# Two mixtures of experts ahead of two attention layers: expert weights prepared during the dense mixture, 32 matmuls in a routed tile, shares carried in the rows

## The chip, the cores and the metric

The kernel runs on one core of a Trainium2 chip. The metric is the device time of one execution in microseconds (us). Engines are named as in the profile: PE (TensorE matmul), PEld (TensorE weight load), DVE (VectorE), ACT (ScalarE), POOL (GpSimd), SP (SyncE); SPq, ACTq and POOLq are DMA transfers that these engines issue. PSUM is TensorE's result memory (eight banks of 128x512 fp32 here), SBUF the working memory.

## What is computed

x holds 32 samples of 128 tokens of 128 features, 4096 tokens in all.

```python
# dense mixture (L0_cond): all 8 experts and a shared one, F = 512
g = einsum('bsd,edf->ebsf', h, Wg); u = einsum('bsd,edf->ebsf', h, Wu)
expert_outs = einsum('ebsf,efd->ebsd', silu(g) * u, Wd)
z = (1 - sg) * einsum('be,ebsd->bsd', gating_probs, expert_outs) + sg * shared
# routed mixture (L0_ffn): each token goes to 2 of 8 experts, F = 448
probs = softmax(z @ gate_w.T); top_v, top_i = top_k(probs, 2); top_v /= sum(top_v)
y = sum over the token's two experts of top_v * ((silu(z @ w1[e].T) * (z @ w3[e].T)) @ w2[e].T)
x = x + y
# condition (L1_cond): W[cat] per sample, then two layers of local attention and a gated FFN (L1_ffn)
x = x + L1_ffn(x @ W[cat_ids] + b[cat_ids])
```

## The kernel before

Tokens are worked on in eight tiles of 512, features on the 128 partitions (`xT`, `zT`). Two programs follow each other, with a barrier between: `mixtures` (L89) and `inner_layers` (L926). In the mixtures every matmul keeps nearly the precision of fp32 by splitting both operands into a high part (rounded to fp32r) and a low part (the rest): a product is hi·hi, hi·lo and lo·hi, three matmuls (`gate_up` L386, `down` L401).

**Dense mixture.** The 9 experts' weights are staged once for each group of tiles (`GROUPS`, three groups: 27 staged sets). Each pair of a staged set and a tile is a turn (72 in all), four chunks of 128 hidden features, 36 matmuls of 512 columns. Per chunk ACT forms silu (L553) and rounds the product (L560), DVE multiplies (L674) and forms the low part (L681); per turn DVE weighs the result (L688) and POOL adds it into `zT` (L315, L318). SP loads the next staged set into one of two `stage` slots; `split(w)` on POOL forms the set's high part (L296) and low part (L298) in one of two slots, after the last turn of set w−2. A tile of x is transposed by PE (L411, in chunk 1 of its turn), copied by DVE (L695), rounded by ACT (L564), and its low part formed by DVE from two SBUF buffers (L699).

**Routing.** When a batch of tiles (`BATCHES`) is complete, PE forms the router's logits, DVE picks two experts a token and counts, and places each token's row in a table sorted by expert; POOL scatters the rows, with their number behind the 128 features, into `slot_rows` in DRAM: 64 indirect DMAs (L328), 16 of them after the last turn. The raw weights of the 8 routed experts are loaded after the dense mixture, transposed by PE (L456, L459) and copied to `wbig` by ACT (L579, L580) and DVE (L807).

**Routed tiles.** 23 tiles of 512 rows, each with one expert's weights, in four chunks of 112 hidden features: again 36 matmuls, and four transposes each for the rows coming in (L507) and going out (L514). ACT rounds the tile's weights into `whi` (`cast` L616, three pieces); POOL forms their low part into `wlo` (`split_low` L308, two subtractions; `whi` and `wlo` have three slots). The loop on POOL (L368 to L373) writes the rows of tile i−1 to `y_rows` with four indirect DMAs (`scatter_y` L336) and then prepares the weights of tile i+2:

```python
        for i in range(NTILES):
            if i:
                scatter_y(i - 1)
            if i + 2 < NTILES:
                ...
                split_low(i + 2)
```

DVE copies the rows of tile i−1 from PSUM (`copy_rows` L871) in chunk 3 of tile i, so that `scatter_y(i-1)` begins about when tile i ends.

**Mixing.** At the end of the mixtures ACT loads each token's two result rows (L663), DVE weighs them by the shares and adds (L905, L906, L908), PE transposes (L543), DVE adds to `xT` (L910), tile after tile. SP meanwhile loads the layers' weights and, one matrix a sample, 32 matrices of the condition (L284).

**Inner layers.** SP loads small constants (L1040 to L1052), DVE builds tables from them (L1446 on), PE applies the condition (L1237), DVE adds its bias (L1466), and the first projection of the first layer is L1116.

## Time and profile before

| | us |
|---|---|
| three runs | 1753.44, 1758.15, 1758.56; median 1758.15 |
| the profiled execution, its own time | 1760.88 |
| its span, first to last instruction | 1759.0 |
| PE busy | 1575.7 (90% of the span) |
| DVE, ACT, POOL busy | 1285.8, 1068.0, 923.2 |

The mean TensorE clock that was granted in the span is 0.955 of full speed. PE has the largest share of busy time, but the span is a sequence of stages that differ in what they wait for, so the shares of the whole say little; the rows below go by stage. In a timeline row the bracket gives the idle time of the engine before the instruction and, behind the arrow, the engine and operation that ended it ("issue" where the profile shows nothing that it waited for). In a row for a window the number behind x counts instructions, and the last three columns are the granted TensorE clock, the busy share of the DMA engines and GB/s.

### The profile page before, as it was taken

The numbers are of one execution on the slowest core, as the hardware profiler recorded it, in microseconds if no ns is written. First come the engines' busy times: TensorE is split into PE (matmuls) and PEld (weight loads), VectorE is DVE, ScalarE is ACT, GpSimd is POOL, SyncE is SP. The second block draws the span as 40 slices with busy tenths as digits, with TensorE's granted clock in tenths as the row PEclk, the third lists the DMA queues.
The fourth block names the chain that finished last, engine by engine and source line by source line (L and its number), as shares of the span: only waits on it lengthen the run. The fifth ranks groups of instructions, "written<-read, shape, count | busy, mean of one in ns | idle before, by whom it ended". The sixth has DMA issues, their size and how long they took to land. (4 is left out here: it accounts for less than half of the span.)

```text
span 1759.0 us, 27364 instructions
## 1 busy us (share of the span) xinstructions
PE 1575.7 (90%) x8315; PEld 1163.5 (66%) x8315; DVE 1285.8 (73%) x1912; ACT 1068.0 (61%) x2566; POOL 923.2 (52%) x543
## 2 busy tenths in 40 slices
PE   4999899998999986999982589999879699999788
PEld 3887788886887874777761457777624367777533
DVE  4777777777777755677764499999753699999643
ACT  3555455554555543777760289989742498998542
POOL 3332323383334755577761388888400688888201
PEclk9999999998999997999995799999999899999999
DMA  6123121021011115122135000000100000000001
GB/s 211 66 106 114 60 113 37 19 72 38 19 37 55 54 50 142 32 59 58 57 124 142 17 19 30 30 36 30 37 1 0 12 24 36 30 33 33 25 6 42
DMA packets 86813, 92.53 MB, mean 53 GB/s; under 512 B 11034, under 2 KB 67204, under 8 KB 85444
## 3 DMA queue, kind: packets, MB, share of 16 engines
q1 hardware_dynamic: 73284, 76.98, 13.5%
q0 software_dynamic: 4992, 10.27, 1.8%
q10 hardware_dynamic: 8448, 4.20, 0.9%
q8 instruction: 44, 0.72, 0.2%
q14 instruction: 45, 0.37, 0.1%
HBM read 45.11 MB, written 29.53 MB: 42 GB/s over the span
## 5 line engine op out<-in xcount | busy, mean ns | idle before, releaser
L560 ACT ACTIVATE hh<-ps 128x512 fp32r<-128x512 f32 (+1 forms) x380 | 226.9, 597 | 286.4 <-DVE ps L674 286.4
L681 DVE TENSOR_TENSOR hl<-ps,hh 128x512 fp32r<-128x512 f32 (+1 forms) x380 | 262.6, 691 | 180.5 <-ACT hh L560 173.4
L386 PE MATMUL ps<-xh,whi 128*128 128x512 f32 (+1 forms) x760 | 310.1, 408 | 41.6 <-DVE hl L681 16.8
L386 PE MATMUL ps<-xh,wlo 128*128 128x512 f32 (+1 forms) x760 | 301.3, 397 | 0.0
L386 PE MATMUL ps<-xl,whi 128*128 128x512 f32 (+1 forms) x760 | 301.3, 396 | 0.0
L674 DVE TENSOR_TENSOR ps<-s_buf,ps 128x512 f32<-128x512 f32 (+1 forms) x380 | 263.4, 693 | 50.2 <-PE ps L386 45.7
L553 ACT ACTIVATE s_buf<-ps 128x512 f32<-128x512 f32 (+1 forms) x380 | 227.1, 598 | 43.4 <-PE ps L386 41.3
L318 POOL TENSOR_TENSOR zT<-zT,m_buf 128x512 f32<-128x512 f32 x64 | 82.8, 1293 | 308.2 <-DVE m_buf L688 308.0
L1082 POOL TENSOR_TENSOR rot<-t 128x1024 f32<-128x1024 f32 x64 | 151.3, 2363 | 158.2 <-DVE t L1362 150.7
L1085 POOL TENSOR_TENSOR rr<-ss,minus_half 128x16 f32<-128x16 f32 x64 | 186.3, 2910 | 42.0 <-DVE ss L1388 41.5
L1270 ACT ACTIVATE prob<-sm,nmax 128x128 f32<-128x128 f32 x512 | 198.4, 390 | 2.0 <-DVE nmax L1381 0.6
L386 PEld LDWEIGHTS ps<-xh,whi 128*128 128x128 f32 (+1 forms) x760 | 143.1, 188 | 82.1 <-POOL wlo L298 22.9
L386 PEld LDWEIGHTS ps<-xh,wlo 128*128 128x128 f32 (+1 forms) x760 | 143.1, 188 | 34.6
L386 PEld LDWEIGHTS ps<-xl,whi 128*128 128x128 f32 (+1 forms) x760 | 143.6, 189 | 29.3
L401 PE MATMUL ps<-hh,whi 128*128 128x512 f32 (+1 forms) x380 | 150.5, 396 | 2.3 <-DVE hl L681 2.3
L401 PE MATMUL ps<-hl,whi 128*128 128x512 f32 (+1 forms) x380 | 149.7, 394 | 0.0
L401 PE MATMUL ps<-hh,wlo 128*128 128x512 f32 (+1 forms) x380 | 149.4, 393 | 0.0
L1116 PE MATMUL ps<-wbig,hT 128*128 128x512 f32 x256 | 127.8, 623 | 9.3 <-DVE t L1362 6.1
L1089 POOL TENSOR_TENSOR qkn<-rot,rr 128x1024 f32<-128x1024 f32 x64 | 121.8, 1903 | 9.7 <-issue 2.8
L336 POOL DMA_INDIRECT y_rows<-m_buf,stage x92 | 88.7, 964 | 56.7 <-DVE m_buf L871 28.2
L1143 PE MATMUL ps<-pT,vst 128*64 128x128 f32 x1024 | 101.0, 279 | 5.2 <-ACT oT L1298 5.2
L1195 PE MATMUL ps<-v_all,wbig 128*128 (+3 forms) x192 | 93.9, 617 | 8.1 <-DVE v_all L1424 8.1
(173 smaller groups left out, 2963.9 us busy)
## 6 DMA issues: line engine op xcount, KB each, us to landing
slot_rows<-wbig SPq DMA_DIRECT2D x10, 1677.0 KB, 8.0
vst<-v_all SPq DMA_DIRECT2D x64, 256.0 KB, 2.3
stage<-L_cond_Wg SPq DMA_DIRECT2D x24, 256.0 KB, 2.7
stage<-L_cond_Wu SPq DMA_DIRECT2D x24, 256.0 KB, 3.0
stage<-L_cond_Wd SPq DMA_DIRECT2D x24, 256.0 KB, 4.1
stage<-slot_rows SPq DMA_DIRECT2D x23, 258.0 KB, 2.8
stage<-L_ffn_w SPq DMA_DIRECT2D x24, 224.0 KB, 4.1
zT<-y_rows ACTq DMA_DIRECT2D x16, 256.0 KB, 4.6
```

The costliest lines, as they stand in the source:

```text
L386: mm = pe.matmul(ps[0:cw, bank, :], lhs[:, cols], rhs[:, tokens], start=(k == 0), stop=(k == 2))
L401: mm = pe.matmul(ps[:, bank, :], lhs[0:cw, cols], rhs[0:cw, c, :], start=(c == 0 and k == 0), stop=(c == NCH - 1 and k == 2))
L553: act.activation(s_buf[0:cw, c % 2, :], ps[0:cw, G[c % 2], :], ACT.Silu).then_inc(s_ready, 1)
L560: act.activation(hh[0:cw, c, :], ps[0:cw, U[c % 2], :], ACT.Copy).then_inc(hi_ready, 1)
L674: dve.tensor_tensor(ps[0:cw, U[c % 2], :], s_buf[0:cw, c % 2, :], ps[0:cw, U[c % 2], :], ALU.mult).then_inc(h_ready, 1)
L681: dve.tensor_tensor(hl[0:cw, c, :], ps[0:cw, U[c % 2], :], hh[0:cw, c, :].bitcast(F32), ALU.subtract).then_inc(lo_ready, 1)
L1082: pool.tensor_tensor(rot[:, :], t1[:, :], t2[:, :], ALU.add).then_inc(radd, 1)
L1085: pool.tensor_tensor(rr[:, :], ss[:, t.par], minus_half[:, :], ALU.pow).then_inc(rnorm, 1)
L1089: pool.tensor_tensor(qkn[:, :].rearrange("s (h d) -> s h d", d=DH), rot[:, :].rearrange("s (h d) -> s h d", d=DH), rr[:, :].unsqueeze(2).t ...
L1116: mm = pe.matmul(ps[:, QK + n, :], hT[:, t.par, :], wbig[:, w:w + INNER], start=True, stop=True)
L1143: mm = pe.matmul(ps[DH * (h % 2):DH * (h % 2) + DH, VO, (h // 2) * S:(h // 2 + 1) * S], vst[:, t.par, h * DH:(h + 1) * DH], pT[:, n, :], s ...
L1270: e = act.activation(prob[:, t.par, n, :], sm[:, t.par, n, :], ACT.Exp, bias=nmax[:, t.par, n:n + 1], accum_out=rsum[:, t.par, n:n + 1])
```

## The change

1. The dense mixture has four groups of two tiles (36 staged sets, still 72 turns) and three slots for split weights; POOL's `split(w)` waits for the last turn of set w−3.
2. At the start the identity is loaded alone and first, and the first expert's weights are split by ACT and DVE in three pieces, not by POOL. `take_x` and `round_x` read a tile of x from PSUM.
3. The routed experts' weights are prepared in 24 of the dense mixture's turns (table `PREP`): SP loads a piece, PE transposes it in chunk 1 (`transpose_w` L500), ACT writes the rounded high part to `wbig` (`high_w` L662), DVE forms the low part (`low_part` L790), SP stores it to DRAM (`low_w`, L279).
4. In a routed tile the first three chunks have 128 hidden features and the last one 64, whose gate and up columns share one matmul's 128 columns and whose high and low halves share one down matmul's rows: 32 matmuls. ACT copies the high weights (`high_part` L734, three pieces); POOL loads the low weights of 128x1408 fp32 (704 KB) from `low_w` by DMA (`load_weights` L374), in the place where it subtracted.
5. Each row carries its token's share. POOL raises e to the difference of the two logits (`raise_behind` L380), DVE forms the shares (`name_rows`, four steps), and `copy_rows` (L990) multiplies by them.
6. SP loads the condition's matrices between the row loads of the first 16 routed tiles. The mixing moves to `inner_layers`: one addition on DVE, transposes and condition on PE, the bias by ACT, with the next tile's work between.
7. The inner layers' buffers `sq`, `t1`, `t2`, `rot` lie in `wbig`, `sm` and `prob` in one buffer with the rows that are mixed. Their instructions are as before.

```diff
+        sp.dma_start(cst[:, 0:P], a["consts"][:, 0:P]).then_inc(id_loaded, 16)
...
+            if i < 16:
+                with sp.Fori(2 * i, 2 * i + 2) as b:
+                    cat = sp.value_load(idx[0:1, bass.ds(b, 1)], min_val=0, max_val=NCAT - 1)
+                    sp.dma_start(sel[:, bass.ds(b * D, D)],
+                                 a["L1_cond_W"][bass.ds(cat, 1)].rearrange("o d h -> d (o h)")).then_inc(sel_loaded, 16)
...
         def split(w):
-            sl = w % 2
-            pool.wait_ge(stage_loaded[sl], 48 * (w // 2 + 1))
-            if w >= 2:
-                pool.wait_ge(d_done, (end_of[w - 2] + 1) * NCH)
-            src = slot_of(sl, WSLOT)
+            sl = w % 3
+            pool.wait_ge(stage_loaded[w % 2], 48 * ((w - 1) // 2 + 1))
...
-        def split_low(i):
-            at = i % 3 * WB
-            pool.wait_ge(cast_done, 3 * i + 3)
+        def load_weights(i):
+            pool.wait_ge(d_done, (NA + max(i - 2, 0)) * NCH)
             if i < EB:
...
+                e = i
...
-                src = pool.value_load(table[0:1, 1, i - EB:i - EB + 1], min_val=0, max_val=EB - 1) * WB
-            for rows, lo, n in ((P, 0, 2 * FB), (CB, 2 * FB, NCH * D)):
-                pool.tensor_tensor(wlo[0:rows, at + lo:at + lo + n], wbig[0:rows, bass.ds(src + lo, n)],
-                                   whi[0:rows, at + lo:at + lo + n].bitcast(F32), ALU.subtract).then_inc(w_ready, 1)
...
+                    pool.wait_ge(table_done, 2)
+                e = pool.value_load(table[0:1, 1, i - EB:i - EB + 1], min_val=0, max_val=EB - 1)
+            slot = slice(i % 3 * WB, (i % 3 + 1) * WB)
+            pool.dma_start(wlo[:, slot], low_w[bass.ds(e, 1)].rearrange("o p n -> p (o n)")).then_inc(low_loaded[i % 3], 16)
...
+        scatter(LB - 1, 3)
+        for j in range(BPT):
+            scatter(LB, j)
...
+        for i in range(3):
+            load_weights(i)
+
+        for i in range(1, NTILES):
+            scatter_y(i - 1)
             if i + 2 < NTILES:
-                if i + 2 == EB:
-                    pool.wait_ge(table_done, 2)
-                split_low(i + 2)
+                load_weights(i + 2)
         scatter_y(NTILES - 1)
...
+        def transpose_w(q, n):
+            pe.wait_ge(raw_loaded[q % 2], raw_count(q))
+            bank_x(n)
+            for j in range(piece(q)[1][1] // P):
+                mm = pe.transpose(ps[:, X, j * P:(j + 1) * P], raw[:, q % 2, j * P:(j + 1) * P], ident)
+            mm.then_inc(wt_ready, 1)
...
+                    cols = slice(base + at + c * P, base + at + (c + 1) * P)
+                    three(ps[:, bank, :], wlo, rh[:, cur], rl[:, cur], cols, P, True, True).then_inc(done, 1)
+            else:
+                at_least(pe, lo_ready, v - 1)
+                three(ps[:, U[1], :], wlo, rh[:, cur], rl[:, cur], slice(base + 768, base + 896), P, True, True)\
+                    .then_inc(u_ready, 1)
...
+            cols = slice(base + 896 + c * D, base + 896 + (c + 1) * D)
+            if c < 3:
+                three(out, wlo, hh[:, c, :], hl[:, c, :], cols, P, c == 0, False).then_inc(d_done, 1)
+            else:
+                pe.matmul(out, whi[:, cols], hh[:, 3, :], start=False, stop=False)
+                pe.matmul(out, wlo[64:P, cols], hh[64:P, 3, :], start=False, stop=True).then_inc(d_done, 1)
...
-            act.wait_ge(xT_done, k + 1)
-            act.activation(xh[:, tile(k)], xT[:, tile(k)], ACT.Copy).then_inc(xh_done, 1)
+            act.wait_ge(xt_ready, k + 1)
+            act.activation(xh[:, tile(k)], ps[:, X, :], ACT.Copy).then_inc(xh_done, 1)
+
+        def high_w(q):
+            e, (at, n) = piece(q)
...
+            act.activation(wbig[:, e * WB + at:e * WB + at + n].bitcast(F32R), ps[:, X, 0:n], ACT.Copy).then_inc(wt_act, 1)
...
+        def high_part(i, k):
+            at, n = ((0, 448), (448, 448), (896, 512))[k]
+            if k == 0:
+                act.wait_ge(d_done, (NA + max(i - 2, 0)) * NCH)
+                if i == EB:
+                    act.wait_ge(table_done, 2)
+                if i >= EB:
+                    chosen_w[i] = act.value_load(table[0:1, 1, i - EB:i - EB + 1], min_val=0, max_val=EB - 1)
+            act.activation(whi[:, i % 3 * WB + at:i % 3 * WB + at + n], wbig[:, bass.ds(chosen_w[i] * WB + at, n)],
+                           ACT.Copy).then_inc(hi_copied, 1)
...
+        def take_x(k):
+            dve.wait_ge(xh_done, k + 1)
+            dve.tensor_tensor(xl[:, tile(k)], ps[:, X, :], xh[:, tile(k)].bitcast(F32), ALU.subtract).then_inc(xl_done, 1)
             dve.tensor_copy(xT[:, tile(k)], ps[:, X, :]).then_inc(xT_done, 1)
...
+        def low_part(q):
+            e, (at, n) = piece(q)
+            dve.wait_ge(wt_act, q + 1)
+            at_least(dve, low_stored[q % 2], 16 * (q // 2))
+            dve.tensor_tensor(low[:, q % 2, 0:n], ps[:, X, 0:n], wbig[:, e * WB + at:e * WB + at + n], ALU.subtract)\
...
+        for k in range(3):
+            dve.wait_ge(first_hi, k + 1)
+            part = slice(k * FA, (k + 1) * FA)
+            dve.tensor_tensor(wlo[:, part], slot_of(0, WSLOT)[:, part], whi[:, part].bitcast(F32), ALU.subtract)\
+                .then_inc(first_lo, 1)
+            if k == 1:
+                take_x(0)
         dve.wait_ge(cst_loaded, 16)
...
         def copy_rows(i):
             dve.wait_ge(yt_ready, i + 1)
             if i >= 2:
                 dve.wait_ge(y_scattered[(i - 2) % ZR], 16 * BPT * ((i - 2) // ZR + 1))
-            dve.tensor_copy(yrow[:, i % 2], ps[:, Y, :]).then_inc(yrow_done, 1)
+            dve.tensor_tensor(yrow[:, i % 2].rearrange("p (q d) -> p q d", d=D),
+                              ps[:, Y, :].rearrange("p (q d) -> p q d", d=D),
+                              zr[:, i % ZR, :, D + 1:ROW].to_broadcast([P, BPT, D]), ALU.mult).then_inc(yrow_done, 1)
 
         dve.wait_ge(acc_done, NA)
         split_rows(0)
...
-GROUPS = ((0, 1, 2), (3, 4, 5), (6, 7))
-BATCHES = ((0, 1, 2), (3, 4, 5), (6,), (7,))
-ZS = 3 * BPT
-ROW = D + 1
+
+GROUPS = ((0, 1), (2, 3), (4, 5), (6, 7))
+BATCHES = ((0, 1), (2, 3), (4, 5), (6,), (7,))
+PREP = (9, 11, 13, 14, 15, 16, 17, 27, 29, 31, 32, 33, 34, 35, 45, 47, 49, 50, 51, 52, 53, 63, 64, 65)
+PREP_EXPERTS = (3, 4, 5, 6, 7, 0, 1, 2)
+ZS = 2 * BPT
...
+        def condition(g):
+            pe.wait_ge(mix_added, g + 1)
             at_least(pe, z_done, g - 1)
             for j in range(BPT):
                 b = g * BPT + j
-                mm = pe.matmul(ps[:, g % 2, j * S:(j + 1) * S], wbig[:, W_SEL + b * D:W_SEL + (b + 1) * D],
+                mm = pe.matmul(ps[:, g % 2, j * S:(j + 1) * S], sel[:, b * D:(b + 1) * D],
                                xT[:, b * S:(b + 1) * S], start=True, stop=True)
             mm.then_inc(z_mm, 1)
...
+        for g in range(NT + 1):
+            if g < NT:
+                dve.wait_ge(y_loaded[g % 4], 32 * (g // 4 + 1))
+                at_least(dve, mix_t, g - 1)
+                dve.tensor_tensor(qkn[:, g % 2 * TILE:(g % 2 + 1) * TILE].rearrange("p (q d) -> p q d", d=D),
+                                  y_tok[:, g % 4, 0], y_tok[:, g % 4, 1], ALU.add).then_inc(mixed, 1)
+            if g:
+                dve.wait_ge(mix_t, g)
+                dve.tensor_tensor(xT[:, tile(g - 1)], xT[:, tile(g - 1)], ps[:, MIX_T[(g - 1) % 2], :], ALU.add)\
+                    .then_inc(mix_added, 1)
         for l in range(LAYERS):
             attention(dve, l, step)
             dve.wait_ge(resid, (l + 1) * NB)
```

How the order of instructions moves, at three places. First POOL from the last scatters of the routing to the second routed tile: before,

```order
L328 DMA slot_rows<-zrow,slots 33280x129 x16
L308 TENSOR_TENSOR wlo<-wbig,whi 128x896
L308 TENSOR_TENSOR wlo<-wbig,whi 112x512
L308 TENSOR_TENSOR wlo<-wbig,whi 128x896
L308 TENSOR_TENSOR wlo<-wbig,whi 112x512
L308 TENSOR_TENSOR wlo<-wbig,whi 128x896
L308 TENSOR_TENSOR wlo<-wbig,whi 112x512
L336 DMA y_rows<-m_buf,stage 11520x128 x4
```

and now (L390 is the addition to `zT`, the last one that of the last turn):

```order
L401 DMA slot_rows<-zrow,slots 33280x130 x2
L390 TENSOR_TENSOR zT<-zT,m_buf 128x512
L401 DMA slot_rows<-zrow,slots 33280x130 x4
L380 TENSOR_TENSOR power<-euler,behind 128x4
L401 DMA slot_rows<-zrow,slots 33280x130 x10
L374 DMA wlo<-low_w 128x1408 x3
L409 DMA y_rows<-m_buf,stage 11520x128 x4
L374 DMA wlo<-low_w 128x1408
```

Two of the last 16 scatters stand ahead of the last addition, the power stands between the others, and each pair of subtractions has become one DMA at the same place, behind the four scatters of a tile.

Second PE in a routed tile, from the outgoing transposes to the incoming ones. Before, 6 matmuls of a chunk's gate and up (L386) and 3 of a chunk's down (L401) alternate, from here on:

```order
L514 MATMUL ps<-cst,m_buf 128x128 x4
L386 MATMUL ps<-xh,whi 112x512
L386 MATMUL ps<-xl,whi 112x512
L386 MATMUL ps<-xh,wlo 112x512
L386 MATMUL ps<-xh,whi 112x512
L386 MATMUL ps<-xl,whi 112x512
L386 MATMUL ps<-xh,wlo 112x512
L401 MATMUL ps<-hh,whi 128x512
L401 MATMUL ps<-hl,whi 128x512
L401 MATMUL ps<-hh,wlo 128x512
```

Now (one helper, L462, issues both kinds; high and low rows are halves of the buffer `xl`; "x2" is hi·hi and hi·lo):

```order
L613 MATMUL ps<-cst,m_buf 128x128 x4
L462 MATMUL ps<-xl,whi 128x512 x2
L462 MATMUL ps<-xl,wlo 128x512
L462 MATMUL ps<-hh,whi 128x512
L462 MATMUL ps<-hl,whi 128x512
L462 MATMUL ps<-hh,wlo 128x512
```

The last chunk has three matmuls for gate and up together, where it had six; its down (L599, L600, in the next tile) has two, where it had three.

Third DVE at the start, before:

```order
L667 UNCONDITIONAL_BRANCH
L812 CAST wbig<-cst 128x26
L695 COPY xT<-ps 128x512
L699 TENSOR_TENSOR xl<-xT,xh 128x512
L816 CAST tri<-cst 128x128
```

and now:

```order
L759 UNCONDITIONAL_BRANCH
L907 TENSOR_TENSOR wlo<-stage,whi 128x512 x2
L783 TENSOR_TENSOR xl<-ps,xh 128x512
L784 COPY xT<-ps 128x512
L907 TENSOR_TENSOR wlo<-stage,whi 128x512
L914 CAST wbig<-cst 128x26
```

The cast that waits for POOL's zeros in `wbig` stood ahead of the first x tile; now it stands behind it, and three subtractions of weights stand around it.

## Rows read from the trace of the kernel before

**Rows 1.** stages: window, length, busy us of PE, PEld, DVE, ACT, POOL, clock, DMA

```profile
22.56:667.40 644.84, 620.39 (x2733) 508.93 (x2734) 470.52 (x721) 339.15 (x597) 255.58 (x169) 0.98 0.18 62
667.40:702.00 34.60, 19.60 (x123) 16.49 (x120) 16.19 (x60) 12.94 (x25) 19.96 (x20) 0.70 0.70 181
702.00:918.60 216.60, 215.75 (x1004) 165.54 (x1004) 152.97 (x228) 163.21 (x291) 155.31 (x129) 0.99 0.22 65
918.60:988.10 69.50, 20.59 (x103) 16.76 (x102) 29.23 (x53) 2.79 (x6) 9.06 (x13) 0.56 0.39 100
988.10:1759.00 770.90, 698.24 (x4352) 455.08 (x4352) 612.23 (x848) 546.75 (x1645) 469.37 (x200) 0.97 0.07 25
```

**Rows 2.** the start, in order of time (start us, us, engine, line, operation)

```profile
7.96 1.46 POOL L296 CAST whi<-stage 128x1536 fp32r<-128x1536 f32 x1 [7.54 <-DMA stage<-L_cond_Wd]
18.48 3.42 POOL L298 TENSOR_TENSOR wlo<-stage,whi 128x1536 fp32r<-128x1536 f32 x1
18.67 3.77 DVE L699 TENSOR_TENSOR xl<-xT,xh 128x512 fp32r<-128x512 f32 x1 [2.04 <-ACT xh L564]
22.59 0.77 PE L386 MATMUL ps<-xh,whi 128*128 128x512 f32 x1 [16.71 <-DVE xl L699]
```

**Rows 3.** what PE waited for, 20 to 668 us (total us, times, longest)

```profile
PE ps L386 <- DVE hl L681: 16.8, 8, 3.0
PE ps L386 <- POOL wlo L298: 5.4, 1, 5.4
```

**Rows 4.** the instructions of line 699, the split of x into two parts

```profile
L699 DVE TENSOR_TENSOR xl<-xT,xh x8: 691/3669/3771, 18.7 to 428.9; 128x512 fp32r<-128x512 f32 x8
```

**Rows 5.** two neighbouring windows of the dense mixture, columns as in Rows 1

```profile
140.00:170.00 30.00, 27.00 (x109) 21.73 (x108) 21.62 (x28) 14.16 (x25) 8.75 (x5) 0.89 0.30 116
170.00:200.00 30.00, 27.00 (x121) 22.03 (x120) 22.84 (x31) 14.57 (x26) 8.75 (x5) 1.00 0.23 85
```

**Rows 6.** PE in a routed tile, around the four transposes of line 514

```profile
895.07 0.39 PE L401 MATMUL ps<-hh,wlo 112*128 112x512 f32 x1
895.30 0.60 PE L514 MATMUL ps<-cst,m_buf 128*128 128x128 f32 x4
895.97 0.39 PE L386 MATMUL ps<-xl,whi 128*112 128x512 f32 x1
```

**Rows 7.** the cycle of POOL and PE in the routed tiles

```profile
897.90 0.17 PEld L386 LDWEIGHTS ps<-xh,whi 128*112 128x112 f32 x1 [0.34 <-POOL wlo L308]
898.97 0.98 POOL L336 DMA_INDIRECT y_rows<-m_buf,stage  x1 [1.12 <-DVE m_buf L871]
...
903.75 3.38 POOL L308 TENSOR_TENSOR wlo<-wbig,whi 128x896 fp32r<-128x896 f32 x2
...
907.19 0.17 PEld L386 LDWEIGHTS ps<-xh,whi 128*112 128x112 f32 x1 [0.23 <-POOL wlo L308]
```

**Rows 8.** DMA issues: KB each, median us from issue to landing

```profile
slot_rows<-wbig SPq DMA_DIRECT2D x10, 1677.0 KB, 8.0
...
stage<-L_cond_Wg SPq DMA_DIRECT2D x24, 256.0 KB, 2.7
```

**Rows 9.** POOL's last scatter of routing before the routed tiles

```profile
691.42 0.96 POOL L328 DMA_INDIRECT slot_rows<-zrow,slots  x1 [0.30 <-issue]
```

**Rows 10.** the end of the mixtures and the start of the layers

```profile
929.12 0.96 POOL L336 DMA_INDIRECT y_rows<-m_buf,stage  x1 [0.30 <-issue]
...
935.74 0.69 DVE L905 TENSOR_TENSOR s_buf<-zT,share 128x512 f32<-128x512 f32 x1 [14.02 <-DMA zT<-y_rows]
...
965.75 0.69 DVE L910 TENSOR_TENSOR xT<-xT,ps 128x512 f32<-128x512 f32 x1 [1.21 <-PE ps L543]
...
975.04 0.17 DVE L1446 CAST cat_f<-catb 64x32 f32<-64x32 int32 x1 [8.60 <-DMA b<-L_ffn_b]
...
987.38 0.31 ACT L1256 ACTIVATE hT<-zT 64x128 f32<-64x128 f32 x1 [66.48 <-DVE zT L1466]
```

**Rows 11.** the loads of the result rows: duration ns min/median/max, first and last start

```profile
L663 ACTq DMA_DIRECT2D zT<-y_rows x16: 366/532/1551, 931.7 to 949.7; - x16
```

More of the change, by code:

```diff
@@ L376, in _, with three @@
     def _(pe):
-        def gate_up(n, tokens, c):
-            base, b = place_of(n)
-            cw, at_u, _ = columns(b)
-            v = n * NCH + c
-            for at, bank, free, done in ((0, G[c % 2], s_ready, g_ready), (at_u, U[c % 2], lo_ready, u_ready)):
+        def three(out, lo, hi_in, lo_in, cols, rows, start, stop):
+            for k, (lhs, rhs) in enumerate(((whi, hi_in), (whi, lo_in), (lo, hi_in))):
+                mm = pe.matmul(out, lhs[0:rows, cols], rhs, start=start and k == 0, stop=stop and k == 2)
+            return mm
@@ L841, in _ @@
+                if n == NA - 1 and c == 0:
+                    for k in range(12, 15):
+                        choose(LB - 1, k)
+                if n == NA - 1 and c == 1:
+                    for k in range(4):
+                        name_rows(LB - 1, k)
+                if n == NA - 1 and c >= 2:
+                    for k in range(3 * (c - 2), 3 * (c - 2) + 3):
+                        place(LB - 1, k)
         remainder(NA - 1, NCH - 1)
         weigh(NA - 1)
-        last = len(BATCHES) - 1
@@ new lines, in _, with rows_multiply @@
+        for k in range(6):
+            place(LB, k)
+        for k in range(1, 4):
+            name_rows(LB, k)
+        make_table()
+        def rows_multiply(i, c):
+            v = (NA + i) * NCH + c
+            part = slice(0, P) if c < 3 else slice(64, P)
+            dve.wait_ge(s_ready, v + 1)
+            dve.wait_ge(u_ready, v + 1)
+            dve.tensor_tensor(ps[part, U[c % 2], :], s_buf[part, c % 2, :], ps[part, U[c % 2], :],
+                              ALU.mult).then_inc(h_ready, 1)
@@ L1228, in ffn @@
             down(l, g, 0)
-        pe.wait_ge(layers_loaded, LAYER_LOADS)
-        pe.wait_ge(onehot_done, 2)
-        pe.matmul(ps[:, 7, 0:NB], biases[:, :], onehot[:, :], start=True, stop=True).then_inc(bias_ready, 1)
-        for g in range(NT):
+        def condition(g):
+            pe.wait_ge(mix_added, g + 1)
             at_least(pe, z_done, g - 1)
```

709 lines of the change are left out of this document (374 added, 335 removed).

## Prediction

> **What bounds the kernel now.** I read the windows by stage first, since the kernel is a sequence of stages, and then the start [rows 1, 2]. PE is busy for 620 of 645 us in the dense mixture, for 216 of 217 us in the routed tiles and for 698 of 771 us in the layers; before, between and behind the first two lie gaps of 23, 35 and 70 us in which it does little. Time can thus be won in the gaps, by fewer matmuls where nothing else is close behind, and by fewer stops. The change touches all of these but the layers, whose 771 us I leave alone: their instructions are the same, only their buffers move.
>
> Next the waits of PE in the dense mixture: eight stops of 16.8 us and one of 5.4 us [rows 3]. Five of the eight are about 3 us, where a new tile of x is split. That split takes 0.69 us at best but 3.67 at the median [rows 4]; at the start it is seen beside a POOL subtraction of 3.42 us, both reading two SBUF buffers, and ends only when that one is over [rows 2]. A stop costs more than its length: the window with one shows a clock of 0.89, the next, without, 1.00 [rows 5]. Over the stage the clock is 0.98, a loss of about 0.02 x 645 = 13 us [rows 1].
>
> In the routed tiles PE looks like the bound, but its weight load waits for POOL's low weights at every tile, for 0.2 to 0.3 us [rows 7]. Both cycles take the same time: PE needs 36 matmuls at 0.23 and two groups of transposes at 0.44 (from 895.30 to 895.97, less one matmul) [rows 6], 9.2 us; POOL starts four scatters at 898.97, 1.4 us after PE ran out at 897.56, subtracts from 903.75, and lets PE go at 907.19, after 9.6 us [rows 7]. The stage gives 216.6 / 23 = 9.4 us a tile [rows 1].
>
> **The change, stage by stage.**
>
> *Start, -13.* The first matmul is at 22.59 [rows 2], behind a split of the weights on POOL that begins at 7.96, the zeros, the wait of x's copy behind these and the slow split. Now ACT and DVE do pieces of 512 columns as they land; x and the first two weights should be there before 6, as all three of the first set have landed by 7.96. Three copies and three short subtractions put the first matmul at about 9.5. If POOL's first split blocks a DVE subtraction as in rows 2, 3 us of it return.
>
> *Dense mixture, -11.* Reading x from PSUM ends the blocking, and a third slot lets POOL finish a set early: 16.8 + 5.4 go, and the 13 of the clock [rows 1, 3], 35 in all. Added: 24 groups of transposes on PE at 0.44 [rows 6], 10.6; the seven x turns' short stops, the remainder of rows 3 after five of 3.0 being 0.6 each, 4; pieces of raw weights or their copies late in the densest turns, 3; a block at the first sets, 3; routing steps in the last two turns, 3. ACT (339 of 645 busy) and DVE (470) have the room for 24 copies and subtractions of 0.6 to 0.7 [rows 1]; nine more sets cost POOL 9 x 4.9 us of its 390 idle. Together 24.
>
> *Transition, -5.* Before, the last scatter ends 25.0 us after the dense mixture [rows 9] and the first routed matmul follows 9.6 us later, at 702.0 [rows 1]. Two scatters of 1.27 us now stand ahead of the last addition, and the raw weights' transposes are gone, though a power and share steps are new. I take 30 us for 35.
>
> *Routed tiles, +14.* PE saves four matmuls, 0.9 of 9.2 us; I take 8.4 a tile, a little over the 8.3, for its small waits. ACT, with 163.2 / 23 = 7.1 us a tile [rows 1], stays below. But POOL's DMA stands where its subtraction stood. Tile i+2 can begin C after tile i ends, with C = 1.4 + 4.8 for the scatters + 0.3 of issue + L, L being the time to land 704 KB. Between lies one tile of 8.4; if C is more, every second tile waits by the difference. The trace has no such load. Bounds: 256 KB landed in 2.7 us, 1677 KB in 8.0 [rows 8]; a line through both gives 4.4 for 704 KB, and I take 4.5, nearer the small one, as size has it. So C = 11.0, and every second tile waits 2.6 us. The stop costs clock as well: 0 to 2 us a pair, from the 0.11 x 30 = 3.3 us that a 3 us stop cost in rows 5; I take 1.0. The stage is two tiles at 8.4 and 1.5 for the last tile's down (18.3), ten pairs of C + 8.4 + 1.0, and the tile left over: 18.3 + 110 + 92.4 + 10 = 231, against 216.6. With L = 2.7 and no loss it is 203, with 8.0 and a loss of 2 it is 276.
>
> The Trainium skill (DMA: Bandwidth & Descriptors, "Anatomy of one DMA — SWDGE (gpsimd) path") fits 2.0 us plus the bytes over 436 GB/s for a DMA issued by POOL, an estimate of 3.65 us here. By it the stage would be 9 us shorter than by the line of the rows.
>
> *End, -26.* From the last routed matmul to the first of the layers it is 69.6 us [rows 1]: 11.5 to the last scatter's end at 930.1, 5.7 to the first addition, eight tiles in (965.75 + 0.69 - 935.74) / 8 = 3.84 us each, one after the other, 8.6 for the barrier and the small loads, 13.1 for the condition [rows 1, 10]. Now the small loads start when the mixtures end and hide the landing of the rows: 10 + 8.6, and 1.5 of tables, before the first addition, at about 20. The tiles overlap on three engines. ACT is the slowest, with two load issues (0.37 to 1.55 each, median 0.53 [rows 11]; I take 0.9, as its engine is busier now) and four activations (0.31 each by the nearest row, [rows 10]): 3.0 a tile. Eight give 24, so 43.5 in place of 69.6. The bounds are 2.0 and 4.3 a tile, 36 and 54.
>
> Sum: -13 - 11 - 5 + 14 - 26 = -41. The profiled execution took 1760.9, which is 2.7 above the median of the runs, so 1720 against it and **1717** against the median. One can tell about 0.3%, 5 us, from no change.
>
> **The rivals.**
>
> *R1, the load hides.* If POOL's load lands within 1.9 to 2.7 us, PE sets the pace: 1.5 + 23 x 8.4 = 195 to 203 in the routed tiles, and the kernel takes 1681 to 1690. For it: the DMA engines are busy for only 0.22 of that stage [rows 1]. Against it: 256 KB alone takes 2.7 [rows 8], and here 704 must land behind four scatters.
>
> *R2, the load comes too late; slower.* The same place, the other way. The rest of the change wins 55 us; the routed tiles eat that from 272 us on, which is C = 14.1 with a loss of 2 a pair, so L = 7.6, or L = 8.6 with a loss of 1. At L = 8.0 to 9.5 the kernel takes 1750 to 1780. For it: 1677 KB took 8.0 [rows 8]; POOL describes the transfer itself, at 0.96 us for each indirect one [rows 7], and row loads and condition matrices share the DMA engines. Against it: by size the load belongs nearer to 4.
>
> The Trainium skill (SBUF — State Buffer, the "DVE blocks DMA" trap) says that a DVE operation that holds the port shared with GpSimd keeps descriptors of a GpSimd DMA from being written. By that rule R2 would gain; rows 2 and 4 agree that two such operations block each other, and no row here shows a DMA blocked.
>
> *R3, the preparation stalls the dense mixture.* A piece of raw weights that comes late stops PE in chunk 1, and with it the clock. At 24 turns, 1 us each is 24 us: 1741. Against it: a set of three times 256 KB lands in about 4 us, a turn takes 9, and a piece is at most 256 KB.
>
> *R4, the end does not overlap.* The additions, transposes and activations could run one after the other behind the loads, so that only 6 of 26 us come: 1737.
>
> **How the numbers follow.** Chances: the forecast 0.55 (L of 3 to 6.5, 1695 to 1740), R1 0.15, R2 0.15, R3 0.10, R4 0.05. The range of 1688 to 1757 leaves out two thirds of R1 and most of R2, about 0.2. Slower by over 5 us needs most of R2 and a little of R3 with a late load, 0.13; within 5 us the rest of R2, 0.05; faster 0.82.
>
> **What would show it.** First matmul near 9.5. In the dense mixture no stops of 3 us, a clock near 1.00, 24 groups of four transposes at about 0.44. In the routed tiles a wait of about 2.6 us of PE's weight load for the DMA of the low weights at every second tile, none at the others, and the stage at 231; no wait and under 205 is R1, over 4 us at every second tile R2. From the last routed matmul to the first of the layers about 43 us. The prediction is wrong if the routed tiles' time is set by ACT (whose chain of silu, rounding and copies has little room at 8.4) or if the layers' 771 us move with their buffers.

## The result, and the profile after

The changed kernel took 1742.9 us (median of 4 runs, 1741.1 to 1745.0), the kernel before 1758.4 beside it: a ratio of 0.9918 with a 95% interval of 0.9897 to 0.9940. It is faster by 15.5 us, or 0.8%, which is clear of the noise but small. The sign was forecast, and the time lies inside the range, but the gain is well under half of the 41 us forecast. The profiled span is 1741.9 us. The windows by stage, cut at PE's instructions as in [rows 1] (window, length, busy us of PE, PEld, DVE, ACT, POOL with their counts, clock, DMA share, GB/s):

```profile
8.60:651.90 643.30, 624.25 (x2824) 510.89 (x2824) 473.60 (x789) 350.39 (x622) 313.93 (x197) 0.99 0.29 96
651.90:686.03 34.13, 4.39 (x22) 3.48 (x23) 9.21 (x43) 6.02 (x12) 18.63 (x20) 0.53 0.41 126
686.03:923.09 237.06, 209.78 (x912) 159.59 (x912) 154.78 (x228) 160.99 (x288) 94.09 (x106) 0.95 0.43 128
923.09:970.00 46.91, 16.43 (x102) 14.70 (x103) 12.54 (x26) 10.37 (x36) 7.99 (x12) 0.64 0.41 105
970.00:1741.90 771.90, 700.05 (x4352) 455.13 (x4352) 612.86 (x848) 548.24 (x1646) 469.79 (x200) 0.97 0.07 25
```

Against [rows 1] and [rows 2], in us:

| stage | before | after | difference | forecast |
|---|---|---|---|---|
| start, to the first matmul | 22.6 | 8.6 | -14.0 | -13 |
| dense mixture | 644.8 | 643.3 | -1.5 | -11 |
| transition | 34.6 | 34.1 | -0.5 | -5 |
| routed tiles | 216.6 | 237.1 | +20.5 | +14 |
| end | 69.5 | 46.9 | -22.6 | -26 |
| layers | 770.9 | 771.9 | +1.0 | 0 |

The start and the end moved about as forecast, and the routed tiles lost more than forecast. The dense mixture and the transition hardly moved: in the runs below that leave it alone the dense mixture takes 641.2 to 643.5, so its 1.5 us are within what one run differs from another. The dense mixture is 9.5 us short of its forecast, the routed tiles 6.5, the transition 4.5, the end 3.4.

**Dense mixture.** What waited there, 8 to 652 us (engine, tile, line, what it waited for: total us, times, longest):

```profile
PE ps L462 <- DVE hl L770: 18.5, 13, 4.9
DVE low L790 <- DMA low_w<-low: 20.9, 6, 6.3
```

Reading x from PSUM did end the blocked splits. Each split now takes 0.68 us (duration in ns, as in [rows 4]), and behind the first one no x turn shows a stop of PE over 0.15 us, where five had been of 3.0:

```profile
L783 DVE TENSOR_TENSOR xl<-ps,xh x8: 682/684/684, 7.8 to 446.7; 128x512 fp32r<-128x512 f32 x8
```

But stops of 18.5 us remain for the 16.8 + 5.4 of [rows 3], and most of them have a new cause: DVE waits six times, 20.9 us in all, in `low_part` (L790), before it may overwrite a slot of `low` that is still to be stored. Directly behind these six waits PE stops for 13.0 of the 18.5 us; 2.6 stand near the start, the rest beside routing steps. One such wait, in DVE's and PEld's timelines:

```profile
151.78 0.56 DVE L790 TENSOR_TENSOR low<-ps,wbig 128x384 fp32r<-128x384 f32 x1 [6.32 <-DMA low_w<-low]
152.99 0.29 PEld L462 LDWEIGHTS ps<-xh,whi 128*128 128x128 f32 x1 [5.35 <-DVE hl L770]
```

SP's timeline ahead of it shows why the slot was late:

```profile
131.22 0.60 SPq L271 DMA_DIRECT2D raw<-L_ffn_w  x1
140.64 0.34 SPq L243 DMA_DIRECT2D stage<-L_cond_Wg  x1
...
142.39 0.34 SPq L307 DMA_DIRECT2D slot_rows<-wbig  x1
142.79 0.42 SPq L279 DMA_DIRECT2D low_w<-low  x1
...
145.25 1.23 SPq L279 DMA_DIRECT2D low_w<-low  x1
```

The piece that this slot held was ready at 128.1 (the subtraction two before). Between 131.8 and 140.6 SP issues nothing: it stands in front of the load of a staged set (L243) until POOL has split the set that holds the slot. Then a fill of 1690 KB (L307) goes out ahead of the store (L279), which starts at 142.8, 15 us late, and lands 9 us later. The two longest of the six waits have such a fill ahead of them: DVE goes on 9.0 and 7.7 us after those stores were issued, in the other four 3.9 to 4.7 us after. SP's waits for POOL, 100 to 600 us:

```profile
SPq L243 <- POOL wlo L363: 393.9, 27, 20.6
```

**Transition.** POOL's last scatter is over at 673.1, 21.2 us after the dense mixture, about where the forecast has it (30 less 9.6, so 20.4). In order of time, POOL's three loads of low weights, SP's first row loads and PE's first transposes:

```profile
673.10 1.72 POOL L374 DMA_DIRECT2D wlo<-low_w  x3
...
674.50 5.20 SPq L322 DMA_DIRECT2D stage<-slot_rows  x4
...
683.27 1.09 PE L606 MATMUL ps<-cst,stage 128*128 128x128 f32 x4 [21.40 <-DMA stage<-slot_rows]
```

From the row loads to the transposes it is 8.8 us; before, the same step took 3.1 (695.88 to 699.00). POOL has put three loads, 2.1 MB, on the DMA engines 1.4 us ahead.

**Routed tiles.** The mechanism is the forecast one. The loads (KB each, median us from issue to landing), and a pair of tiles: POOL's last scatter and its load, then PE's weight load that waits ("issue" here, as the profile does not see through PE's three waits; PE goes 4.55 us after the load's issue):

```profile
wlo<-low_w POOLq DMA_DIRECT2D x23, 704.0 KB, 4.6
```

```profile
707.56 0.18 PEld L600 LDWEIGHTS ps<-hh,wlo 64*128 64x128 f32 x1 [0.35 <-issue]
...
709.57 0.96 POOL L409 DMA_INDIRECT y_rows<-m_buf,stage  x1 [0.30 <-issue]
710.52 0.60 POOL L374 DMA_DIRECT2D wlo<-low_w  x1
...
715.07 0.30 PEld L462 LDWEIGHTS ps<-xl,whi 128*128 128x128 f32 x2 [2.95 <-issue]
```

PE's own idle time before its matmuls in this stage, for the same stops; in two of them the profile does name the load:

```profile
PE ps L462 <- issue: 21.0, 10, 2.9
PE ps L462 <- DMA wlo<-low_w: 4.7, 2, 2.4
```

The landing of 4.6 us was taken as 4.5. The stop at every second tile was forecast at 2.6: by the weight load's row it is 2.8 in the mean of ten, by PE's own idle time 2.4. The tiles between do not stop. Against the sum, a tile without a stop takes 8.64 us in the mean (8.54 to 8.99), not 8.4 (707.56 shows a part: PE's weight load of the last chunk's 64 rows waits 0.35 us at each tile, 8.0 us over the 23), and the clock of the stage is 0.95. Two things the sum did not have: the stage begins at a granted clock of 0.55 (686 to 692), and an eleventh stop of 1.2 us of PE at 911.5, as the last load, issued at 904.07 in the midst of SP's loads of the layers' weights, took 7.4 us.

**End.** POOL's last scatter and its first instruction of the layers' program, DVE's first operation there, and PE's first projection:

```profile
932.86 0.96 POOL L409 DMA_INDIRECT y_rows<-m_buf,stage  x1 [0.30 <-issue]
936.30 0.20 POOL L1200 MEMSET ones_d<- 128x128 f32 x1 [2.48 <-POOLq L88]
949.27 0.17 DVE L1587 CAST cat_f<-catb 64x32 f32<-64x32 int32 x1 [23.64 <-DMA b<-L_ffn_b]
...
970.00 2.46 PE L1222 MATMUL ps<-wbig,hT 128*128 128x512 f32 x4 [2.22 <-ACT hT L1376]
```

The first addition came 28 us after the last matmul instead of 20, because DVE stood 23.6 us until the last of 13 small loads had landed. These could be issued only once POOL had come through to the layers' program, at 936.2, 13.1 us after the last matmul where 10 was forecast; from there to the last landing it took another 13.1, where 8.6 was. Then a tile took 2.4 us, not 3.0 (the additions run from 950.9 on, L1222 at 970.0).

### The profile page after: what moved, and what is told of

The parts are those of the page before. It is cut to its first block and busy times, and to the rows that moved or that the text cites. A ratio compares the mean times of both kernels' runs of the same rounds, so it can differ in the third digit from the quotient of the medians.

```text
span 1741.9 us, 27385 instructions
## 1 busy us (share of the span) xinstructions
PE 1556.0 (89%) x8216; PEld 1144.5 (66%) x8216; DVE 1265.1 (73%) x1937; ACT 1080.3 (62%) x2608; POOL 907.8 (52%) x542
## 5 line engine op out<-in xcount | busy, mean ns | idle before, releaser
L462 PE MATMUL ps<-xl,whi 128*128 128x512 f32 x898 | 337.7, 406 | 27.5 <-issue 21.0
L651 ACT ACTIVATE hh<-ps 128x512 fp32r<-128x512 f32 x288 | 172.5, 599 | 268.8 <-DVE ps L765 268.8
L770 DVE TENSOR_TENSOR hl<-ps,hh 128x512 fp32r<-128x512 f32 x288 | 199.1, 691 | 121.6 <-ACT hh L651 117.1
L462 PE MATMUL ps<-xh,whi 128*128 128x512 f32 x576 | 231.9, 403 | 20.3 <-DVE hl L770 17.1
L1188 POOL TENSOR_TENSOR wbig<-wbig 128x1024 f32<-128x1024 f32 x64 | 151.5, 2366 | 171.3 <-DVE wbig L1503 163.5
L462 PE MATMUL ps<-xh,wlo 128*128 128x512 f32 x576 | 226.6, 393 | 0.0
L390 POOL TENSOR_TENSOR zT<-zT,m_buf 128x512 f32<-128x512 f32 x64 | 83.0, 1296 | 258.6 <-DVE m_buf L776 258.3
L765 DVE TENSOR_TENSOR ps<-s_buf,ps 128x512 f32<-128x512 f32 x288 | 199.2, 692 | 23.6 <-PE ps L462 23.5
L462 PEld LDWEIGHTS ps<-xl,whi 128*128 128x128 f32 x898 | 169.1, 194 | 63.8 <-issue 33.6
L1389 ACT ACTIVATE smp<-smp,nmax 128x128 f32<-128x128 f32 x512 | 198.4, 390 | 2.0 <-DVE nmax L1522 0.6
L645 ACT ACTIVATE s_buf<-ps 128x512 f32<-128x512 f32 x288 | 172.1, 598 | 22.4 <-PE ps L462 22.1
L462 PE MATMUL ps<-hh,whi 128*128 128x512 f32 x357 | 141.3, 396 | 1.4 <-DVE hl L770 1.4
L462 PEld LDWEIGHTS ps<-xh,whi 128*128 128x128 f32 x576 | 109.3, 190 | 47.4 <-DVE hl L770 22.2
L462 PE MATMUL ps<-hh,wlo 128*128 128x512 f32 x357 | 140.3, 393 | 0.0
L462 PE MATMUL ps<-hl,whi 128*128 128x512 f32 x357 | 140.1, 392 | 0.0
L1222 PE MATMUL ps<-wbig,hT 128*128 128x512 f32 x256 | 128.7, 627 | 9.2 <-DVE wbig L1503 5.5
L462 PEld LDWEIGHTS ps<-xh,wlo 128*128 128x128 f32 x576 | 109.4, 190 | 23.6
```

The lines of the kernel that those rows point to most:

```text
L462: mm = pe.matmul(out, lhs[0:rows, cols], rhs, start=start and k == 0, stop=stop and k == 2)
L645: act.activation(s_buf[:, c % 2, :], ps[:, G[c % 2], :], ACT.Silu).then_inc(s_ready, 1)
L651: act.activation(hh[:, c, :], ps[:, U[c % 2], :], ACT.Copy).then_inc(hi_ready, 1)
L765: dve.tensor_tensor(ps[:, U[c % 2], :], s_buf[:, c % 2, :], ps[:, U[c % 2], :], ALU.mult).then_inc(h_ready, 1)
L770: dve.tensor_tensor(hl[:, c, :], ps[:, U[c % 2], :], hh[:, c, :].bitcast(F32), ALU.subtract).then_inc(lo_ready, 1)
L1188: pool.tensor_tensor(rot[:, :], t1[:, :], t2[:, :], ALU.add).then_inc(radd, 1)
```

## The experiments

All are edits of the changed kernel, its medians beside runs of the kernel before on the same chip. Their stages (us), cut as above; the last column is the step from POOL's last scatter to its first instruction of the layers' program:

| run | median us | ratio to before, 95% interval | dense | transition | routed | end | step |
|---|---|---|---|---|---|---|---|
| changed kernel | 1742.9 | 0.9918 [0.9897, 0.9940] | 643.3 | 34.1 | 237.1 | 46.9 | 2.5 |
| load first | 1709.5 | 0.9725 [0.9704, 0.9745] | 641.8 | 34.0 | 204.0 | 47.4 | 2.6 |
| store first | 1721.9 | 0.9799 [0.9776, 0.9821] | 623.5 | 33.9 | 234.6 | 47.3 | 2.5 |
| loads before scatters | 1745.3 | 0.9930 [0.9908, 0.9951] | 643.5 | 30.4 | 237.9 | 53.4 | 9.5 |
| bias apart | 1737.3 | 0.9881 [0.9858, 0.9904] | 641.2 | 33.8 | 240.0 | 39.8 | 2.5 |
| all four | 1684.7 | 0.9586 [0.9573, 0.9599] | 622.3 | 30.4 | 203.6 | 46.9 | 9.5 |
| halves swapped | 1686.1 | 0.9591 [0.9578, 0.9604] | 622.7 | 30.4 | 202.5 | 46.6 | 9.5 |
| half load | 1733.2 (one run) | | 643.2 | 33.9 | 222.7 | 46.4 | 2.5 |
| without early loads | 1684.1 | 0.9573 [0.9549, 0.9597] | 622.3 | 33.8 | 204.0 | 41.3 | 2.6 |
| loads between | 1688.1 | 0.9601 [0.9576, 0.9626] | 622.2 | 32.2 | 203.4 | 47.0 | 9.5 |

**1. Load first.** Is it the place of the load behind the scatters that stops the routed tiles?

```diff
         for i in range(1, NTILES):
-            scatter_y(i - 1)
             if i + 2 < NTILES:
                 load_weights(i + 2)
+            scatter_y(i - 1)
```

> One edit on the changed kernel: POOL issues the low weights of tile i+2 ahead of the four scatters of tile i-1, not behind them. Theory: the routed tiles stop only because the load stands behind the scatters, which wait for the end of tile i; issued when tile i-1 is done it lands long before tile i+2. The stops of 2.9 us at every second tile go, the stage falls from 237 us to about 203 (23 tiles of 8.65 and a slow start), the kernel from 1743 to about 1709. Rival: the load is not the bound, but ACT's chain or the transfers' share of the DMA engines; then the stage stays at 216 or more and the kernel above 1722, or the scatters, now queued behind 704 KB, land late and stop DVE's copies.

The stage (columns as above) and PE's clock:

```profile
685.93:889.96 204.03, 199.42 (x912) 154.79 (x912) 153.45 (x228) 160.86 (x288) 93.30 (x105) 0.99 0.50 149
```

204.0 us where 203 was expected, the clock back at 0.99, and 33 us off the kernel. PE is busy for 199 of the 204 us. The load is no shorter (704 KB, again 4.6 us at the median); it is only issued when the slot comes free, in chunk 1 of tile i, and no longer after tile i has ended. The scatters behind it delayed nothing that shows: within the stage POOL waited for their landing twice, in 8.2 us, at the last tiles and off PE's path. The row loads land a little later (260 KB in 4.4 us at the median, 3.8 before the edit), and PE's transposes wait for them six times, 3.4 us in all.

**2. Store first.** Do DVE's six waits come from SP's order?

```diff
         for n in range(NA):
+            if n - 1 in prep_turn:
+                store_low(prep_turn[n - 1])
+            if n + 2 in prep_turn:
+                load_raw(prep_turn[n + 2])
             for w in range(5, NS):
                 if n == end_of[w - 5] + 1:
                     load_staged(w)
             ...
-            if n - 1 in prep_turn:
-                store_low(prep_turn[n - 1])
-            if n + 2 in prep_turn:
-                load_raw(prep_turn[n + 2])
```

> One edit on the changed kernel: in each turn of the dense mixture SP issues the store of the low weights and the raw loads ahead of the load of the next staged set. Theory: DVE's six waits for a store (20.9 us, some 13 us of PE stops) come from SP, which stands in front of a staged set's load until POOL has split a set, with the store queued behind. With the store ahead the six waits go; the dense mixture falls from 643 to about 626 us (13 of stops, 4 of clock), the kernel to about 1726. Rival: the store itself is slow, since the zero fills of 1690 KB and the staged sets share the DMA engines; then the waits stay near 20 us in all and the kernel stays above 1738.

The dense mixture fell by 19.8 us, to 623.5, and there is no wait for a store left among its waits; PE's stops for DVE are

```profile
PE ps L462 <- DVE hl L770: 4.7, 7, 1.8
```

The clock of the stage is 1.00. So about 13 us of stops and some 6 us of clock (0.01 of the stage) came from the order on SP: a store of 256 KB that stood behind a wait of up to 20.6 us for something else. The edit puts the fills behind the stores too and so does not tell the two apart. By the landings above (9.0 and 7.7 us behind a fill, about 4.3 without) an estimate is that the fills made some 8 of DVE's 20.9 us.

**3. Loads before scatters.** Does the first row load wait for the three loads of low weights?

```diff
         raise_behind(LB)
+        for q in range(2):
+            pool.wait_ge(low_stored[q], 16 * 3 * EB // 2)
+        for i in range(3):
+            load_weights(i)
         scatter(LB - 1, 3)
         ...
-        for q in range(2):
-            pool.wait_ge(low_stored[q], 16 * 3 * EB // 2)
-        for i in range(3):
-            load_weights(i)
```

> One edit on the changed kernel: the first three loads of low weights are issued ahead of the last nine scatters of the routing, not behind them. Theory: the first rows' load takes 8.8 us from its issue to PE's transposes, against 3.1 before the change, because three loads of 704 KB issued 1 us earlier share the DMA engines with it. Moved ahead they are over by then: the transition falls from 34.1 to about 30 us, the kernel to about 1739. Rival: the last scatters, queued behind 2.1 MB, land later by as much; the transition stays at 34 or more and the kernel at 1743.

The transition fell as expected, 34.1 to 30.4, with ten scatters behind the loads (the expectation says nine): from the row loads to the transposes it is 3.1 us again (676.44 to 679.58). But the kernel did not get faster: the end grew by 6.5 us. POOL's first instruction of the layers' program, with the idle time before it:

```profile
929.36 0.96 POOL L409 DMA_INDIRECT y_rows<-m_buf,stage  x1 [0.30 <-issue]
939.80 0.20 POOL L1200 MEMSET ones_d<- 128x128 f32 x1 [9.48 <-POOLq L88]
```

9.48 us stand there instead of the 2.48 before the same instruction in the changed kernel (936.30). In between no engine and hardly a DMA is busy; run 8 has more on it.

**4. Bias apart.** Does DVE wait for small loads that it does not need yet?

```diff
-        sp.dma_start(catb[:, :], ...).then_inc(small_loaded, 16)
-        sp.dma_start(biases[:, :], a["L1_cond_b"]).then_inc(small_loaded, 16)
+        sp.dma_start(catb[:, :], ...).then_inc(bias_loaded, 16)
+        sp.dma_start(biases[:, :], a["L1_cond_b"]).then_inc(bias_loaded, 16)
...
-        dve.wait_ge(small_loaded, SMALL)
+        dve.wait_ge(bias_loaded, 32)
         dve.tensor_copy(cat_f[:, :], catb[:, :]).then_inc(onehot_done, 1)
```

(`tab_c` and `tab_s`, with a wait for `small_loaded`, move behind the mixing.)

> One edit on the changed kernel: the two small loads that the condition's bias needs have a semaphore of their own, and DVE builds the layers' tables behind the mixing. Theory: the first addition of the mixing comes 28 us after the last routed matmul, not 20, because DVE waits for 13 small loads that share the DMA engines with 2 MB of result rows; with a wait for two loads it comes at about 20, and the end falls from 47.2 to about 39 us, the kernel to about 1735. Rival: the result rows themselves land late, so that the tiles wait for them instead; the end falls by less than 2 us.

DVE's first operation of the layers' program:

```profile
942.11 0.17 DVE L1588 CAST cat_f<-catb 64x32 f32<-64x32 int32 x1 [15.17 <-DMA biases<-L_cond_b]
```

It comes 17.7 us after the last matmul (924.41), not 26.2, and the end takes 39.8 us for 46.9. The rival has a small part: the additions now wait for result rows seven times, 6.6 us in all (2.6 in the changed kernel).

**5. All four edits,** the diffs of 1 to 4 together.

> All four edits together: low weights loaded ahead of the scatters in the routed tiles, stores ahead of the staged sets on SP, the first three loads ahead of the last nine scatters, the bias's loads with a semaphore of their own. Theory: the four stops lie in four stages and don't share a cover, so their gains add: 33 (routed tiles) + 21 (dense mixture) + 4 (transition) + 8 (end) off 1743, about 1677; the first rows come at about 30 us after the dense mixture, the end takes about 40. Rival: one gain hides another (the loads ahead of the scatters meet the early loads in one queue, and the row loads get later): 1685 or more.

1684.7 us. Three gains add up, 33 + 20 + 4; the fourth is eaten by the 9.48 us step, which this run has as well. Nearly the rival's number came (1685 or more), though not for its reason.

**6. Halves swapped.** Is the wait of 0.35 us that of partitions 64 to 127?

```diff
-            act.activation(s_buf[64:P, 1, :], ps[0:64, U[1], :], ACT.Silu)...
+            act.activation(s_buf[0:64, 1, :], ps[64:P, U[1], :], ACT.Silu)...
...
-            pe.matmul(out, wlo[64:P, cols], hh[64:P, 3, :], start=False, stop=True)...
+            pe.matmul(out, wlo[0:64, cols], hh[0:64, 3, :], start=False, stop=True)...
```

(and the matching halves in the raw loads and in DVE's product and low part.)

> The four edits, and the last chunk's gate and up change sides: the high half of its hidden rows lies in partitions 0 to 63, the low half in 64 to 127, so that the matmul of 64 rows takes partitions 0 to 63. The arithmetic is the same. Theory of the tile's 8.65 us (0.25 over the sum of its parts): PE's weight load of the 64 rows waits 0.35 us at every tile because its rows lie at partitions 64 to 127 while the matmul before uses all 128; at 0 to 63 the wait goes and the stage loses up to 23 x 0.35 = 8 us, the kernel 1677 to about 1670. Rival: the wait belongs to a matmul of 64 rows wherever they lie; no change within 2 us.

No: 1686.1 us against 1684.7, and the row is unchanged.

```profile
PEld ps L600 <- issue: 8.0, 23, 0.4
```

The theory fell: the wait does not go with the place of the rows. Nor does it come with any smaller number of rows, as in the kernel before a matmul of 112 rows starts 0.24 us after one of 128 (891.83 to 892.07). That it goes with the 64 rows is what is left; no run had another number there.

**7. Half load.** How does the stop follow the size?

```diff
+            part = WB if i < 3 else WB // 2
-            pool.dma_start(wlo[:, slot], low_w[bass.ds(e, 1)]...
+            pool.dma_start(wlo[:, i % 3 * WB:i % 3 * WB + part], low_w[bass.ds(e, 1), :, 0:part]...
```

> The changed kernel, with only the first half (352 KB) of a tile's low weights loaded from the fourth tile on; the rest of the slot keeps older values, so the low part of the second half is that of another expert. Theory: tile i+2 begins a scatter time and L after tile i ends; by the line through 256 KB in 2.7 us and 704 KB in 4.6 us, L falls to about 3.1, each stop from 2.9 to about 1.4, the stage from 237 to about 217 (10 stops of 1.5 less, and some clock). Rival: L is nearly all fixed cost (issue and completion), so the stops stay over 2.4 and the stage over 230.

The landings, and the first such stop in order of time:

```profile
wlo<-low_w POOLq DMA_DIRECT2D x20, 352.0 KB, 3.4
```

```profile
710.51 0.59 POOL L374 DMA_DIRECT2D wlo<-low_w  x1
712.49 0.58 ACT L734 ACTIVATE whi<-wbig 128x448 fp32r<-128x448 f32 x1
714.02 0.30 PEld L462 LDWEIGHTS ps<-xl,whi 128*128 128x128 f32 x2 [1.91 <-ACT whi L734]
```

The row of PE's weight load names ACT's copy, but that was over at 713.07; PE goes 3.5 us after the load's issue, as L asks. L is 3.4 us for half the bytes (3.1 expected), this stop 1.9 us for 2.95 (1.4 expected), the stage 222.7 (217): between the theory's numbers and the rival's, and nearer the theory. Most of the missing 5.7 us of the stage is one stop near its end, of another kind:

```profile
888.49 0.58 POOL L374 DMA_DIRECT2D wlo<-low_w  x1
...
895.40 0.30 PEld L462 LDWEIGHTS ps<-xl,whi 128*128 128x128 f32 x2 [4.39 <-issue]
```

This last load stands in the midst of SP's loads of the layers' weights (884.8 to 890.9) and takes 6.9 us, not 3.4. So the size sets the stop, in part: 352 KB cost 1.2 us, and by the line through the two sizes an estimate of 2.2 us of the 4.6 would be there whatever the size. The Trainium skill (DMA: Bandwidth & Descriptors, "Anatomy of one DMA — SWDGE (gpsimd) path") gives by its fit of 2.0 us plus the bytes over 436 GB/s estimates of 3.65 us for the full and 2.8 for the half load. Both landed later here, by 0.95 and 0.6 us; the fixed part of 2.2 is near that fit's, the rate, about 300 GB/s, is below it. The traffic that shared the DMA engines (share 0.38 to 0.43) may be the rest of it; no run had the load alone.

**8. Where do the 7 us of the step come from?** Two orders of the first three loads, on top of the other three edits: behind the scatters again, and each between two of the last scatter pairs.

```diff
         scatter(LB - 1, 3)
-        for j in range(BPT):
-            scatter(LB, j)
         for q in range(2):
             pool.wait_ge(low_stored[q], 16 * 3 * EB // 2)
-        for i in range(3):
-            load_weights(i)
+        for j in range(BPT):
+            if j:
+                load_weights(j - 1)
+            scatter(LB, j)
```

(That is the second, against the changed kernel; the first leaves this place as it is.)

> Three of the four edits: the first three loads of low weights stand behind the routing's scatters again. Theory: the early loads win 3.7 us in the transition and cost 7.0 us at the change from the mixtures' program to the layers' (POOL's first instruction there came 9.48 us after its last scatter in the three runs with that edit, 2.5 in the others). Without the edit the transition is 34 us again, that step 2.5, and the kernel 3 us faster than with all four: about 1681. Rival: the 9.48 come from the pace of the routed tiles (the kernel with all four edits has both) and stay; then 1688.

> The same three edits, with the first three loads each between two of the last four scatter pairs. Theory: what makes the 7.0 us at the change of programs is the place of the loads among POOL's instructions, not their being early; so the step is 2.5 or 9.5 by chance of the place, and the transition falls to about 31 us in either case: 1678 with 2.5, 1685 with 9.5. Rival: any load ahead of the scatters brings the 7.0 us.

Without early loads the step is 2.6 us and the transition 33.8, with loads between 9.5 and 32.2:

```profile
883.62 0.20 POOL L1201 MEMSET ones_d<- 128x128 f32 x1 [2.63 <-POOLq L88]
```

```profile
886.29 0.20 POOL L1201 MEMSET ones_d<- 128x128 f32 x1 [9.48 <-POOLq L88]
```

In all four runs with a load ahead of the scatters the step is 9.48, in all six of the changed kernel without one 2.5 to 2.6. The trace has a name for it: the releaser `POOLq L88` is a DRAIN, the last instruction of POOL's part of the mixtures' program, and all engines begin the layers' program behind it. In the changed kernel, in run 3, and in the kernel before (count, duration in ns, start):

```profile
L88 POOLq DRAIN  x1: 4210/4210/4210, 931.8 to 931.8; - x1
L88 POOLq DRAIN  x1: 12842/12842/12842, 926.7 to 926.7; - x1
L83 POOLq DRAIN  x1: 12522/12522/12522, 926.5 to 926.5; - x1
```

In these three it ends 2.2, 9.2 and 8.9 us after POOL's last scatter. So the kernel before has the long form as well, without any load of low weights; there it cost nothing, as the mixing kept the other engines in the mixtures' program until 966. In the six short runs the DRAIN starts behind the third of the last four scatters, in the long ones behind the first. What decides between the two forms is open. Among the runs of the changed kernel the long one goes with the early loads, but the kernel before shows that it does not need them. It eats the 3.7 us that the early loads win.

The kernel without early loads took 1684.1 us (1680.3 to 1685.6; 1681 was expected, 1688 by the rival), the one with all four edits 1684.7 (1684.2 to 1686.9): the same within their spread, and both over 4% faster than the kernel before.

## Why the prediction was right and where it was wrong

**Start, right.** -14.0 for -13: the first matmul at 8.6, by the path described.

**Dense mixture, the step that failed.** The removal was right: the stops of [rows 3, 4] went, and in run 2 the clock is 1.00. The added work was taken at 24 us, of which "pieces of raw weights or their copies late in the densest turns" were 3. Run 2 shows what there was beside it: the store of the low pieces, on SP, behind a wait for POOL. It cost 19.8 us, more than all of the missing 9.5. Without it the stage would have given -21, so the rest of the addition was less than assumed: 623.5 is 13.7 over what the removal of 35 leaves of 644.8, and the 24 groups of transposes at 0.44 are 10.6 of that. The 4 us for short stops at the x turns, for one, did not come: in the kernel before such stops stand at routing steps, as at 302.98, and not at x turns, and now no x turn stops PE. So half of the stores' cost was covered by allowances for other things, which is luck. The prediction priced the new loads by their size and the engines by their room (ACT, DVE, POOL), and not the queue that issues the stores: it did not ask what stands ahead of a store on SP, nor who waits for its slot. R3 named such a stall, with a late raw load as its cause. Raw loads stopped PE once, for 0.6 us; R3's size was near the truth, and its cause was not.

**Transition, a missed collision.** The scatters ended at +21.2 as expected, but the way from there to the first transposes was taken over from the kernel before. The change puts three loads of 704 KB there; run 3 shows that they cost 3.7 us.

**Routed tiles, right in mechanism, mis-sized.** The order of POOL's queue, C of the end of a tile, stops at every second tile: all seen, and run 1 shows the cause by taking only the order away. L was 4.6 for 4.5. The tile was taken at 8.4 and is 8.64 (5.5 us over 23): four matmuls fewer save 0.9 us, but a matmul of 64 rows costs a wait that the row of 0.23 us a matmul did not show. The low clock at the stage's start was in no term. The stop itself was about the size forecast. R1 did not occur; its time for the stage, 195 to 203, is about what the stage takes when the same load is issued earlier (204.0). R2 did not occur: L stayed far from 7.6. Nothing here shows descriptors held back by DVE as the rule in the Trainium skill (SBUF — State Buffer, the "DVE blocks DMA" trap) would have it, but the stage is no test of the rule: every operation of DVE in it reads PSUM, none copies from SBUF to SBUF.

**End, right in sum, by two errors.** -22.6 for -26: the first addition 8 us later than forecast, the tiles 0.6 us shorter each (and the forecast's own terms add to 44.1, not 43.5). Of the 8 us, 4.5 are the 13 small loads, taken at the 8.6 us of [rows 10]; there the DMA engines' busy share was 0.22, here it is 0.79. The other 3.1 lie ahead of them, with POOL's DRAIN, which no term had. Run 4 shows that the wait for the small loads could go. R4 did not occur: the tiles overlapped.

**Layers.** 771.9 for 770.9: the moved buffers cost nothing to speak of.

So L came out as in the likeliest case (4.6, in its 3 to 6.5), but the time, 1742.9, lies just beyond that case's 1740, because of errors outside L. Three of them are of one kind: each new transfer was priced by its own length, and not by what stands ahead of it in its queue or beside it on the DMA engines. These are 19.8 us (the stores, of which the forecast's other allowances covered half), 3.7 (run 3) and 7 (run 4).

## What to carry to other kernels

A transfer that is added to a queue costs what the instructions ahead of it wait for, so for each one write down what stands ahead of it, when that is released, and who needs the slot that it frees; the cure in two of the stages was a change of order alone, worth 33 and 20 us. A load for a slot should be issued when the slot comes free, not behind work that waits for something later. When two stages both "just fit", look at which one's order can be moved before making either shorter.

## What the runs showed that was not expected

The weight load of a matmul of 64 rows, right behind one of 128, waits 0.35 us whether its rows lie at partitions 0 or 64; with the spacing of the matmuls it costs about 0.3 us a tile, a third of what the four matmuls saved. And POOL's DRAIN at the change from one program to the next ends 2.2 to 2.4 us after its last scatter in some programs and some 9 us after it in others. Among the runs of the changed kernel the long form goes with the place of three DMAs, some 250 us ahead of that change; the kernel before has it without them. The cause is open.
